# Row maxima of the last attention handed on in halves of a batch, and its exponentials six steps behind instead of ten

## The chip, the cores and the metric

The kernel runs on one core of a Trainium2 chip. Its engines are called PE (TensorE), DVE (VectorE), ACT (ScalarE), POOL (GpSimd) and SP (SyncE, which only issues DMAs here). The metric is device time of one execution in microseconds; lower is better.

## What is computed

Two residual layers over 4 x 512 tokens of 128 channels. Layer 0 (a gated recurrence plus two blocks of windowed attention and feed-forward) is not touched. Layer 1 normalises its input and adds causal attention with 16 heads of 8 channels and a gated feed-forward whose inputs and weights are rounded to 4-bit blocks of 16:

```python
xn = _layernorm(x, axis=-1)
x = x + _L1_attn_ref(xn, ...) + _L1_ffn_ref(xn, ...)

# attention
scores = jnp.einsum('bhtc,bhkc->bhtk', q, k) * scale        # 16 heads of 8 channels
scores = jnp.where(causal, scores, -jnp.inf)
attn = jax.nn.softmax(scores, axis=-1)
out = jnp.einsum('bhtk,bhkc->bhtc', attn, v)
# feed-forward: down(silu(gate(xn)) * up(xn)), each through
xq = fp4_quant_dequant(x)     # blocks of 16 of the last dim: max |x| / 6 as scale, round to the grid
```

## The kernel before

All of it is one program with a hand-written instruction order for every engine. The change lies in its last part, the loop over steps `k` in `range(STEPS)`, which every engine runs in its own version.

**Two passes over the scores.** The softmax of a row needs its maximum. Pass one (`query_scores`, L1383 and L1387) multiplies queries by keys with the queries on the partitions, adds the causal mask with a product against `identb`, and VectorE reduces each row to a negated maximum (L1014, into `nm`). Pass two (`key_scores`, L1407) computes the same scores with the keys on the partitions, in such a way that the product already subtracts the maxima: the packed queries `q_pack` have extra rows that hold them. ScalarE takes the exponential (L662, in the last steps L657), GpSimd clears the part above the diagonal (L446), and TensorE multiplies by the values (`weighted_values`, L1427). A step `k` handles one pair of heads of one batch, 8 steps a batch, 32 (`PAIRS1`) in all; pass two of pair `e` stands in step `k = e + LAG`, with LAG = 10. So steps 0 to 9 have maxima only, 10 to 31 both, 32 to 41 exponentials only, and 5 more drain the rest. Value products of a finished couple of pairs stand three to four steps behind their exponentials.

**The maxima's way from one pass to the other** is the hand-over. After the 8 steps of a batch, GpSimd splits its maxima into three bf16 parts (`maxima_in_parts`, L427 to L433), TensorE transposes them into half of bank pE (`rounded_maxima`, L1470, at the end of step 8, 16, 24, 32), ScalarE copies them to `nmT` (`drain_maxima`, L636, at the start of the next step), and SyncE issues six DMAs of 8 KB into the rows of `q_pack` (L323). TensorE waits for them (`nm_packed`) at the start of step 10, 18, 26, 34.

**The feed-forward in the same steps.** There are 16 token tiles. In each of steps 0 to 7 (`UNITS`) TensorE makes gate and up products of two tiles (L1496, L1497; even tiles into pC, odd ones into pE), ScalarE takes SiLU of the gate (L675), and VectorE multiplies it by up (L994, `up_mul`). A pair of tiles is then quantised over two steps: VectorE's part (`quantise`, from step `QUANT_AT` = 8 on, last operation L780, signal `q_c`), and GpSimd's (`quantised_hidden`, L356, L358, L418), which in GpSimd's order stands ahead of the maxima and of the masks of its step. From step `TILE_AT` = 11 on, TensorE transposes one tile a step within `key_scores` (L1404), and a step later makes its down product within `query_scores` (L1380).

**Banks.** Each of pA, pB, pC, pE holds two banks of 128 x 512. Maxima alternate between pA and pB in the steps with gate and up products, later between pA and pC; exponentials use pB, after step 32 also pA and pC. pE holds value products and every transposed block. The queues run in program order on each engine, and all waits are explicit semaphores. The outputs of a batch (L1456, L1529) stand in steps 22, 30, 38 and 46.

Of the kernel before, what the change touches and what calls it, by code (L numbers as in the profile page):

```python
# [24 lines left out]
H1, DH1 = 16, 8  # L25
# [15 lines left out]
LAG = 10  # L41
# [9 lines left out]
QUANT_AT = UNITS  # L51
# [6 lines left out]
def network(nc, x, Wa, Wx, ba, bx, Lam, wqkv, q_scale, k_scale, wo, ln_g, ln_b, w1, b1, w2, b2,  # L58
# [7 lines left out]
    with ctx:  # L66
# [85 lines left out]
        nmT_bank = pE[0:3 * H1, 1, 0:SEQ // 2].bitcast(bf16)  # L152
# [63 lines left out]
        nm_res = sb("nm_res", [P, TPB, H1])  # L216
        nm_parts = sb("nm_parts", [P, TPB, 3, H1], bf16)
        nmT = sb("nmT", [3 * H1, 2, SEQ], bf16)
# [14 lines left out]
        def max_pair(k, p):  # L233

            return (pA, pC if k >= UNITS else pB)[(3 * k + p) % 2]
# [20 lines left out]
        proj_ps proj_done proj_h proj_r proj_m proj_l pv_zero vaug_zero v1_ps v1_done packed0 packed1 packed2 packed3 packs_set nm_packed0 nm_packed1 nm_packed2 nm_packed3 stored0 stored1 stored2 stored3  # L256
# [11 lines left out]
        def _(sp):  # L268
# [48 lines left out]
            for b in range(BATCH):  # L317

                sp.wait_ge(s("nmT_done"), b + 1)
                for a in range(2):  # L320
                    for k in range(3):
                        row = 64 * a + 8 * k + PARTS
                        sp.dma_start(q_pack[row:row + 1, :, b * SEQ:(b + 1) * SEQ],  # L323
                                     nmT[k * H1 + a:(k + 1) * H1:2, b % 2, :]).then_inc(s(f"nm_packed{b}"), 16)
# [12 lines left out]
        def _(pool):  # L337
# [83 lines left out]
            def maxima_in_parts(b):  # L421

                pool.wait_ge(s("m_done"), 32 * (b + 1))
                if b >= 1:
                    pool.wait_ge(s("nmT_ps"), b)
                src = nm[:, b % 2, :, :]
                pool.tensor_copy(nm_parts[:, :, 0, :], src).then_inc(s("nm_h"), 1)  # L427
                pool.wait_ge(s("nm_h"), b + 1)
                pool.tensor_tensor(nm_res[:, :, :], src, nm_parts[:, :, 0, :], ALU.subtract).then_inc(s("nm_r"), 1)
                pool.wait_ge(s("nm_r"), b + 1)  # L430
                pool.tensor_copy(nm_parts[:, :, 1, :], nm_res[:, :, :]).then_inc(s("nm_m"), 1)
                pool.wait_ge(s("nm_m"), b + 1)
# [4 lines left out]
            for e in range(PAIRS1):  # L437

                if e % 2 == 0 and e // 2 < UNITS:
                    quantised_hidden(e // 2)  # L440
                if e % 8 == 6 and e // 8 + 1 < BATCH:
                    maxima_in_parts(e // 8 + 1)
# [8 lines left out]
        def _(act):  # L451
# [214 lines left out]
            for k in range(STEPS):  # L666
                e = k - LAG
                probs = 0 <= e < PAIRS1
                for i in range(2) if k < UNITS else ():

                    t = 2 * k + i
# [3 lines left out]
                    act.activation(sg[:, i, :], (pC, pE)[i][:, 0, 0:I1], ACT.Silu).then_inc(s("silu_done"), 1)  # L675
                drain_maxima(k)
# [9 lines left out]
        def _(dve):  # L686
# [370 lines left out]
        def _(pe):  # L1057
# [375 lines left out]
            def transposed_values(k):  # L1433

                e = k - LAG
                if e >= 5 and e % 2 == 1 and (e - 5) // 2 < BLOCKS:
# [7 lines left out]
                    pe.wait_ge(s("nmT_done"), min(k // 8, BATCH))  # L1444
# [29 lines left out]
            for k in range(STEPS):  # L1474
# [136 lines left out]
```

## Time and profile before

| | |
|---|---|
| three runs | 752.36, 759.79, 759.38 us; median 759.38 |
| the profiled execution | 757.74 us, of which the profile's span is 756.0 |
| PE busy | 648.7 us (86%), 4633 matmuls |
| DVE busy | 558.3 us (74%) |
| ACT busy | 441.6 us (58%) |
| POOL busy | 329.5 us (44%) |
| mean granted TensorE clock | 0.935 of 2.4 GHz |
| DMA queue | 17132 packets, 6.4% of 16 engines |

Busy time of an engine is the time in its instructions, waits left out. In a timeline row stand the start, the duration, the engine, the line of the program, the operation, what it writes and reads, how many were merged, and in brackets how long the engine stood idle before and what ended that. The chain of waits is followed back from the last instruction; in it "issue" is time in which nothing that the profile shows was waited for, SPq is SyncE's queue. The granted clock is 1.00 at 2.4 GHz and 0.50 at 1.2 GHz; between them it is a mean over a stretch.

### The profile page before, as it was taken

What the parts mean: (1) busy time and instruction counts of PE and PEld (TensorE: products, weight loads), DVE (VectorE), ACT (ScalarE), POOL (GpSimd) and SP (SyncE); (2) the same over time, 40 slices, a digit from 0 to 9 for tenths busy, and PEclk for the clock granted to TensorE, in tenths of its full rate; (3) what the DMA queues carried; (4) which work ended last, traced back from release to release, by engine and by line L of the source; (5) the groups of instructions that cost most, each with busy time, mean ns of one, the idle gap of its engine ahead of it and who ended that gap; (6) DMA issues with size and microseconds to landing.
All of it is one profiled execution on the core that took longest, in us unless ns stands there. A gap on an engine that the chain in (4) does not pass through costs nothing.

```text
span 756.0 us, 12294 instructions
## 1 busy us (share of the span) xinstructions
PE 648.7 (86%) x4633; PEld 371.6 (49%) x4633; DVE 558.3 (74%) x880; ACT 441.6 (58%) x719; POOL 329.5 (44%) x272
## 2 busy tenths in 40 slices
PE   3549999997799958999997889865988999999785
PEld 2126666766444536667766545433432444444232
DVE  5898999997355469999997247785899889857211
ACT  3838899997212258999997213343224556556673
POOL 5444666663003066666663132522004666542341
PEclk9968999999999989999999989996995899999898
DMA  6500000000000000000000000143200000000000
GB/s 183 145 0 2 1 1 1 2 1 1 1 1 0 0 2 1 1 2 2 1 2 1 2 0 1 42 127 93 75 0 4 1 3 2 1 4 2 32 15 15
DMA packets 17190, 14.51 MB, mean 19 GB/s; under 512 B 6210, under 2 KB 15212, under 8 KB 17132
## 3 DMA queue, kind: packets, MB, share of 16 engines
q1 hardware_dynamic: 17132, 13.73, 6.4%
q8 instruction: 37, 0.61, 0.3%
q14 instruction: 21, 0.17, 0.1%
HBM read 6.19 MB, written 1.05 MB: 10 GB/s over the span
## 4 chain that ended last, share of the span: by engine, by line
PE 42%; DVE 6%; issue 5%; ACT 3%; POOL 3%; SPq 1%; DMA 1%; ACTq 0%; POOLq 0%; DVEq 0%
PE pE L1427 5%; PE pB L1407 3%; PE pC L1281 3%; PE pB L1237 2%; PE pE L1320 2%; PE pA L1383 2%; PE pC L1202 1%; PE pA L1213 1%; PE pE L1206 1%; PE pA L1387 1%; SPq L323 1%; PE pB L1291 1%; PE pE L1262 1%; PE pA L1305 1%; PE pA L1306 1%
## 5 line engine op out<-in xcount | busy, mean ns | idle before, releaser
L372 POOL TENSOR_TENSOR arena<-arena 128x512 f32<-128x512 f32 x64 | 85.3, 1354 | 116.8 <-ACT arena L585 63.1
L381 POOL TENSOR_TENSOR rn<-ss,mhalf 128x16 f32<-128x16 f32 x32 | 104.8, 3275 | 14.5 <-DVE ss L869 11.5
L662 ACT ACTIVATE arena<-pB 128x512 f32<-128x512 f32 x132 | 64.2, 525 | 36.5 <-PE pB L1407 36.3
L446 POOL TENSOR_SCALAR_AFFINE_SELECT arena<-arena 128x256 f32<-128x256 f32 (+1 forms) x96 | 45.8, 502 | 81.4 <-ACT arena L662 57.5
L1281 PEld LDWEIGHTS pC<-arena 128*128 128x128 f32 x512 | 60.5, 193 | 17.2 <-ACT arena L545 17.1
L1281 PE MATMUL pC<-arena 128*128 128x128 f32 x512 | 65.9, 282 | 2.7 <-ACT arena L545 2.6
L1237 PE MATMUL pB<-identf,arena 128*128 128x128 f32 x256 | 37.6, 293 | 25.3 <-DVE arena L905 24.5
L1427 PE MATMUL pE<-arena 128*9 128x256 f32 (+2 forms) x640 | 50.5, 394 | 8.5 <-POOL arena L446 4.6
L1014 DVE TENSOR_REDUCE nm<-pA 128x2 f32<-128x1024 f32 (+1 forms) x64 | 51.0, 817 | 7.2 <-PE pA L1387 6.9
L541 ACT ACTIVATE arena<-pB 64x512 f32<-64x512 f32 x64 | 37.9, 592 | 31.0 <-PE pB L1237 30.5
L522 ACT ACTIVATE arena<-pC,b1e_sb 128x512 f32<-128x512 f32 (+1 forms) x24 | 16.4, 683 | 60.0 <-PE pC L1202 60.0
L391 POOL TENSOR_TENSOR rst<-var,mhalf 128x4 f32<-128x4 f32 x8 | 8.1, 1010 | 99.1 <-DVE var L959 99.1
L891 DVE TENSOR_REDUCE mx<-pC 128x8 f32<-128x1024 f32 x32 | 39.2, 1224 | 14.4 <-PE pC L1281 14.3
L1320 PEld LDWEIGHTS pE<-arena 128*64 128x64 f32 x1024 | 32.4, 137 | 28.4 <-ACT arena L577 28.4
L1014 DVE TENSOR_REDUCE nm<-pC 128x2 f32<-128x768 f32 (+3 forms) x48 | 38.1, 815 | 10.4 <-PE pC L1387 10.3
L1237 PEld LDWEIGHTS pB<-identf,arena 128*128 128x128 f32 x256 | 29.6, 149 | 32.3 <-DVE arena L905 32.2
L1320 PE MATMUL pE<-arena 128*64 128x65 f32 x1024 | 36.9, 225 | 7.2 <-ACT arena L577 7.2
L905 DVE TENSOR_TENSOR arena<-arena,rn 128x1024 f32<-128x1024 f32 x32 | 41.5, 1298 | 1.8 <-POOL rn L381 1.8
L585 ACT ACTIVATE arena<-pA 128x1024 f32<-128x1024 f32 x32 | 32.8, 1024 | 16.8 <-PE pA L1306 16.8
L878 DVE TENSOR_TENSOR arena<-arena 128x512 f32<-128x512 f32 x64 | 41.7, 691 | 0.0
L867 DVE TENSOR_REDUCE ss<-arena 128x16 f32<-128x1024 f32 x32 | 38.7, 1208 | 4.1 <-ACT arena L588 4.0
L886 DVE TENSOR_TENSOR arena<-arena 128x1024 f32<-128x1024 f32 x32 | 39.2, 1226 | 2.9
(238 smaller groups left out, 1517.4 us busy)
## 6 DMA issues: line engine op xcount, KB each, us to landing
arena<-arena SPq DMA_DIRECT2D x48, 128.0 KB, 2.4
arena<-wqkv SPq DMA_DIRECT2D x2, 768.0 KB, 5.2
x_tok<-x SPq DMA_DIRECT2D x4, 256.0 KB, 3.9
out<-lru_out SPq DMA_DIRECT2D x4, 256.0 KB, 2.3
arena<-w SPq DMA_DIRECT2D x2, 341.0 KB
rope_sb<-rope SPq DMA_DIRECT2D x1, 512.0 KB, 5.1
arena<-wo SPq DMA_DIRECT2D x2, 256.0 KB
arena<-nmT SPq DMA_DIRECT2D x24, 8.0 KB
```

What stands on the lines that cost most here:

```text
L372: pool.tensor_tensor(ropeA[:, v].rearrange("p (h d) -> p h d", h=HEADS), raw[:, g % 2, v].rearrange("p (h d) -> p h d", h=HEADS), table[:, ...
L381: pool.tensor_tensor(rn[:, g % 2, :], ss[:, g % 2, :], mhalf[:, :], ALU.pow).then_inc(s("rn_done"), 1)
L446: pool.affine_select(v, v, [[0, v.shape[1]], [1, P]], ALU.is_ge, zero, base=0, channel_multiplier=-1).then_inc(s("e_masked"), 1)
L662: act.activation(slot[:, a, lo:hi], pB[:, a, 0:hi - lo], ACT.Exp).then_inc(s("e_done"), 1)
L878: dve.tensor_tensor(ropeB[:, v].rearrange("p (h a d) -> p h a d", h=HEADS, a=2), swapped, table[:, l, n, 1, pos, :].rearrange("p (a d) -> ...
L886: dve.tensor_tensor(qk[:, g % 2, :], ropeA, ropeB, ALU.add).then_inc(s("rope_added"), 1)
L905: dve.tensor_tensor(qk_heads, qk_heads, rn[:, g % 2, :].unsqueeze(2).broadcast_to([P, 2 * HEADS, DH]), ALU.mult).then_inc(s("roped"), 1)
L1014: dve.tensor_reduce(nm[:, b % 2, qt, 2 * r:2 * r + 2], max_pair(k, p)[:, :, lo:hi], AX.X, ALU.max, negate=True).then_inc(s("m_done"), 1)
L1237: mm = pe.transpose(pB[:, k // 4, (k % 4) * P:(k % 4 + 1) * P], qk[:, c % 2, k * P:(k + 1) * P], identf[:, :])
L1281: mm = pe.matmul(dst, q_diag[:, c % 2, w, r, :, :].rearrange("p a q -> p (a q)"), keys, start=False, stop=(r == PAIRS - 1))
L1320: mm = pe.matmul(pE[64 * a:64 * a + 64, w, r * (DH + 1):(r + 1) * (DH + 1)], pT[:, u * P + 64 * a:u * P + 64 * a + 64], vals[:, e % 4, 2 * ...
L1427: mm = pe.matmul(pE[32 * j:32 * j + DH1 + 1, 0, lo:hi], v_aug[:, b * TPB + kt, 4 * hg + j, :], pT1[:, (2 * h + j // 2) % PT_SLOTS, j % 2, ...
```

## The change

- `LAG` is 6. Pass two of pair `e` stands in step `e + 6`: steps 0 to 5 have maxima only, 6 to 31 both, 32 to 37 exponentials only, then 5 more; 43 steps instead of 47.
- The hand-over goes by half batches (`HALVES` = 8, four pairs of heads each, `HH` = 8 maxima columns). Transposes stand at the end of steps 4, 8, ... 32, copies at the start of steps 5, 9, ... 33, waits for the landings at the start of steps 6, 10, ... 34. There are 48 DMAs of 4 KB. GpSimd splits half `g` in pair `e = 4g - 2`, again behind the quantisation, where there is one.
- The 16 gate and up products are spread over six steps (`GATED`): 3, 3, 2, 3, 3, 2. The third of a step stands behind the last scores, ahead of the transposes. The transposes in step 4 wait until the bank of the step's last product is free, and step 5's products wait for ScalarE's copy, which lies in the same bank. ScalarE's copy stands ahead of SiLU.
- The quantisation follows at steps 6 to 21 (`QUANT_AT` = 6), tiles are transposed from step 9 and multiplied from step 10 (`TILE_AT` = 9).
- Waits on banks follow the new steps, the tiles `nm_res`, `nm_parts` and `nmT` are half as large per hand-over, and eight semaphores count the landings instead of four. The outputs stand in steps 18, 26, 34 and 42.

```diff
...
-LAG = 10
+LAG = 6
...
-QUANT_AT = UNITS
+GATED = [[t for t in range(TILES) if t * LAG // TILES == k] for k in range(LAG)] + [[]] * 64
+QUANT_AT = LAG
+HALVES = 2 * BATCH
+HH = H1 // 2
...
-    return (pA, pC if k >= UNITS else pB)[(3 * k + p) % 2]
+    return (pA, pC if k >= LAG else pB)[(3 * k + p) % 2]
...
 for b in range(BATCH):
     pack(b)
-for b in range(BATCH):
-    sp.wait_ge(s("nmT_done"), b + 1)
+for g in range(HALVES):
+    b, half = divmod(g, 2)
+    sp.wait_ge(s("nmT_done"), g + 1)
     for a in range(2):
         for k in range(3):
             row = 64 * a + 8 * k + PARTS
-            sp.dma_start(q_pack[row:row + 1, :, b * SEQ:(b + 1) * SEQ],
-                         nmT[k * H1 + a:(k + 1) * H1:2, b % 2, :]).then_inc(s(f"nm_packed{b}"), 16)
+            sp.dma_start(q_pack[row:row + 1, 4 * half:4 * half + 4, b * SEQ:(b + 1) * SEQ],
+                         nmT[k * HH + a:(k + 1) * HH:2, g % 2, :]).then_inc(s(f"nm_packed{g}"), 16)
 for b in range(BATCH):
     sp.wait_ge(s("out_done"), b + 1)
     sp.dma_start(out[:, b * TPB:(b + 1) * TPB, :], res[:, b % 2, :, :]).then_inc(s(f"stored{b}"), 16)
...
-def maxima_in_parts(b):
-    pool.wait_ge(s("m_done"), 32 * (b + 1))
-    if b >= 1:
-        pool.wait_ge(s("nmT_ps"), b)
-    src = nm[:, b % 2, :, :]
+def maxima_in_parts(g):
+    b, half = divmod(g, 2)
+    pool.wait_ge(s("m_done"), 16 * (g + 1))
+    if g >= 1:
+        pool.wait_ge(s("nmT_ps"), g)
+    src = nm[:, b % 2, :, HH * half:HH * (half + 1)]
-    pool.wait_ge(s("nm_h"), b + 1)
+    pool.wait_ge(s("nm_h"), g + 1)
-    pool.wait_ge(s("nm_r"), b + 1)
+    pool.wait_ge(s("nm_r"), g + 1)
-    pool.wait_ge(s("nm_m"), b + 1)
+    pool.wait_ge(s("nm_m"), g + 1)
-    if e % 2 == 0 and e // 2 < UNITS:
-        quantised_hidden(e // 2)
-    if e % 8 == 6 and e // 8 + 1 < BATCH:
-        maxima_in_parts(e // 8 + 1)
+    u = (e + LAG - QUANT_AT) // 2 - 1
+    if e % 2 == 0 and 0 <= u < UNITS:
+        quantised_hidden(u)
+    if e % 4 == 2 and e // 4 + 1 < HALVES:
+        maxima_in_parts(e // 4 + 1)
...
-    if k % 8 == 1 and 1 <= k // 8 <= BATCH:
-        b = k // 8 - 1
-        act.wait_ge(s("nmT_ps"), b + 1)
-        if b >= 2:
-            act.wait_ge(s(f"nm_packed{b - 2}"), 96)
-        act.activation(nmT[:, b % 2, :], nmT_bank, ACT.Copy).then_inc(s("nmT_done"), 1)
+    if k % 4 == 1 and 1 <= k // 4 <= HALVES:
+        g = k // 4 - 1
+        act.wait_ge(s("nmT_ps"), g + 1)
+        if g >= 2:
+            act.wait_ge(s(f"nm_packed{g - 2}"), 96)
+        act.activation(nmT[:, g % 2, :], nmT_bank, ACT.Copy).then_inc(s("nmT_done"), 1)
...
-    for i in range(2) if k < UNITS else ():
-        t = 2 * k + i
+    drain_maxima(k)
+    for t in GATED[k]:
-        act.activation(sg[:, i, :], (pC, pE)[i][:, 0, 0:I1], ACT.Silu).then_inc(s("silu_done"), 1)
-    drain_maxima(k)
+        act.activation(sg[:, t % 2, :], (pC, pE)[t % 2][:, 0, 0:I1], ACT.Silu).then_inc(s("silu_done"), 1)
...
-    dve.wait_ge(s("nm_l"), b - 1)
+    dve.wait_ge(s("nm_l"), 2 * (b - 1))
...
-        if i >= 2 and k < UNITS:
-            hidden_values(2 * k + i - 2)
-if k == UNITS:
+        for t in GATED[k][i - 1:i] if i >= 1 else ():
+            hidden_values(t)
+if k == LAG:
...
-pe.wait_ge(s("nmT_done"), min(k // 8, BATCH))
+pe.wait_ge(s("nmT_done"), min((k - 1) // 4, HALVES))
...
+def gate_and_up(k, i):
+    for t in GATED[k][i:i + 1]:
+        if t >= 2:
+            pe.wait_ge(s("up_mul"), t - 1)
+        if k > 4:
+            pe.wait_ge(s("nmT_done"), 1)
+        bank = (pC, pE)[t % 2]
+        lhs = xqT[:, t // TPB, (t % TPB) * P:(t % TPB + 1) * P]
+        pe.matmul(bank[:, 0, 0:I1], lhs, wguT[:, 0:I1], start=True, stop=True)
+        pe.matmul(bank[:, 1, 0:I1], lhs, wguT[:, I1:2 * I1], start=True, stop=True).then_inc(s("gu_ps"), 1)
-    if k % 8 == 0 and 1 <= k // 8 <= BATCH:
-        b = k // 8 - 1
-        pe.wait_ge(s("nm_l"), b + 1)
+    if k % 4 == 0 and 1 <= k // 4 <= HALVES:
+        g = k // 4 - 1
+        pe.wait_ge(s("nm_l"), g + 1)
+        if g == 0:
+            pe.wait_ge(s("up_mul"), GATED[k][-1] + 1)
...
-if probs and e % 8 == 0:
-    pe.wait_ge(s(f"nm_packed{e // 8}"), 96)
+if probs and e % 4 == 0:
+    pe.wait_ge(s(f"nm_packed{e // 4}"), 96)
-    if u in (1, 3) and k < UNITS:
-        t = 2 * k + u // 2
-        if t >= 2:
-            pe.wait_ge(s("up_mul"), t - 1)
-        bank = (pC, pE)[t % 2]
-        lhs = xqT[:, t // TPB, (t % TPB) * P:(t % TPB + 1) * P]
-        pe.matmul(bank[:, 0, 0:I1], lhs, wguT[:, 0:I1], start=True, stop=True)
-        pe.matmul(bank[:, 1, 0:I1], lhs, wguT[:, I1:2 * I1], start=True, stop=True).then_inc(s("gu_ps"), 1)
+    if u % 2:
+        gate_and_up(k, u // 2)
-        if k == UNITS and p == 0:
+        if k == LAG and p == 0:
...
-            elif 6 * e + 2 * p + a >= 2:
+            if e == 0:
+                pe.wait_ge(s("m_done"), 4 * LAG)
+            if e < TAIL and 6 * e + 2 * p + a >= 2:
+        gate_and_up(k, 2)
...
```

On TensorE, around the first transposes of maxima. Before (end of step 8; names: pA and pC hold pass one, nm_parts the split maxima):

```order
L1383 MATMUL pA<-arena 128x256 [waits m_done]
L1383 MATMUL pA<-arena 128x256
L1387 MATMUL pA<-mask_sb,identb 128x128 x2
L1470 MATMUL pE<-identb,nm_parts 48x128 [waits nm_l]
L1470 MATMUL pE<-identb,nm_parts 48x128 x3
L1383 MATMUL pC<-arena 128x512 [waits m_done]
L1383 MATMUL pC<-arena 128x512
L1387 MATMUL pC<-mask_sb,identb 128x128 x2
```

After (end of step 4 and start of step 5; L1474 and L1475 are the gate and up products, L1489 the transposes, L1388 and L1392 pass one):

```order
L1474 MATMUL pE<-rope_sb,xs 128x352 [waits up_mul]
L1475 MATMUL pE<-rope_sb,xs 128x352
L1489 MATMUL pE<-identb,nm_parts 24x128 [waits up_mul,nm_l]
L1489 MATMUL pE<-identb,nm_parts 24x128 x3
L1388 MATMUL pB<-arena 128x512 [waits m_done]
L1388 MATMUL pB<-arena 128x512
L1392 MATMUL pB<-mask_sb,identb 128x128 x2
L1474 MATMUL pC<-rope_sb,xs 128x352 [waits nmT_done,up_mul]
```

The transposes now stand between a gate-and-up product in pE, whose multiplication they wait for, and step 5, whose product waits for `nmT_done`.

On GpSimd, from the end of the first split of maxima on. Before (L356, L358 and L418 quantise a pair of tiles, L446 masks exponentials):

```order
L433 TENSOR_TENSOR nm_parts<-nm_res,nm_parts 128x4x16 [waits nm_m]
L356 TENSOR_TENSOR arena<-arena 128x704 [waits q_c]
L358 TENSOR_TENSOR arena<-arena 128x704 [waits q_add]
L418 TENSOR_TENSOR arena<-arena,qsc 128x704 [waits q_sub]
L446 AFFINE_SELECT arena<-arena 128x4x128 [waits e_done]
L446 AFFINE_SELECT arena<-arena 128x2x128 [waits e_done] x2
L446 AFFINE_SELECT arena<-arena 128x4x128 [waits e_done]
L446 AFFINE_SELECT arena<-arena 128x2x128 [waits e_done] x2
```

After (the same operations are L360, L362, L422 and L452; L432 to L438 split the maxima):

```order
L438 TENSOR_TENSOR nm_parts<-nm_res,nm_parts 128x4x8 [waits nm_m]
L452 AFFINE_SELECT arena<-arena 128x4x128 [waits e_done]
L452 AFFINE_SELECT arena<-arena 128x2x128 [waits e_done] x2
L452 AFFINE_SELECT arena<-arena 128x4x128 [waits e_done]
L452 AFFINE_SELECT arena<-arena 128x2x128 [waits e_done] x2
L360 TENSOR_TENSOR arena<-arena 128x704 [waits q_c]
L362 TENSOR_TENSOR arena<-arena 128x704 [waits q_add]
L422 TENSOR_TENSOR arena<-arena,qsc 128x704 [waits q_sub]
L432 CAST nm_parts<-nm 128x4x8 [waits nmT_ps,m_done]
L434 TENSOR_TENSOR nm_res<-nm,nm_parts 128x32 [waits nm_h]
L436 CAST nm_parts<-nm_res 128x4x8 [waits nm_r]
L438 TENSOR_TENSOR nm_parts<-nm_res,nm_parts 128x4x8 [waits nm_m]
```

Masks of two pairs now stand ahead of the first quantisation, and the second split stands right behind it; before, that split stood behind the fourth.

## Rows read from the trace of the kernel before

**Rows 1.** Windows: busy PE, PEld, DVE, ACT, POOL; TensorE clock, DMA share, GB/s
```profile
527.10:563.00 35.90, 34.56 (x178) 16.68 (x178) 31.23 (x48) 8.70 (x17) 0.41 (x2) 0.94 0.17 44
563.00:582.70 19.70, 14.39 (x80) 4.55 (x80) 18.83 (x29) 7.27 (x14) 7.56 (x11) 0.57 0.02 4
582.70:684.60 101.90, 99.45 (x839) 45.36 (x838) 83.13 (x138) 56.96 (x140) 58.88 (x78) 0.95 0.01 2
684.60:703.70 19.10, 19.01 (x193) 7.95 (x196) 14.05 (x21) 13.01 (x28) 5.35 (x12) 1.00 0.00 1
703.70:756.00 52.30, 37.61 (x401) 14.62 (x400) 5.78 (x18) 29.68 (x40) 15.15 (x36) 0.88 0.06 22
```

**Rows 2.** Timeline of TensorE, one gate step (step 4)
```profile
545.46 0.39 PE L1383 MATMUL pA<-arena 64*128 64x512 bf16 x2
...
547.79 0.76 PE L1496 MATMUL pE<-rope_sb,xs 128*128 128x352 f32 x2
...
549.07 0.28 PE L1383 MATMUL pA<-arena 64*128 64x256 bf16 x2
...
549.50 0.39 PE L1383 MATMUL pB<-arena 64*128 64x512 bf16 x2
```

**Rows 3.** Timeline of all engines, from step 8's start
```profile
562.98 0.39 PE L1383 MATMUL pA<-arena 64*128 64x512 bf16 x2 [1.27 <-issue]
...
572.82 0.51 DVE L780 TENSOR_SCALAR arena<-arena 128x704 f32<-128x704 f32 x1
```

**Rows 4.** Chain of waits around step 16: start, us, what
```profile
609.19 1.66 POOL arena L356
...
615.37 0.42 PE pE L1470 x4
...
615.81 0.60 ACT nmT L636
...
619.83 1.93 DMA arena<-nmT
```

**Rows 5.** Timeline of TensorE, starts of steps 11, 12, 15, 16, 18, 20
```profile
576.51 0.61 PE L1383 MATMUL pC<-arena 64*128 64x512 bf16 x2
...
578.99 0.61 PE L1383 MATMUL pA<-arena 64*128 64x384 bf16 x4 [1.00 <-DVE nm L1014]
...
582.69 0.82 PE L1383 MATMUL pA<-arena 64*128 64x512 bf16 x2
...
592.03 1.04 PE L1427 MATMUL pE<-arena 128*9 128x256 f32 x8
...
608.57 0.39 PE L1383 MATMUL pA<-arena 64*128 64x512 bf16 x2
...
621.80 0.39 PE L1383 MATMUL pA<-arena 64*128 64x512 bf16 x2
...
633.82 0.39 PE L1383 MATMUL pA<-arena 64*128 64x512 bf16 x2
```

**Rows 6.** Timeline of TensorE, steps 26, 28, 30 and after 32
```profile
673.42 0.39 PE L1383 MATMUL pA<-arena 64*128 64x512 bf16 x2 [0.63 <-DMA arena<-nmT]
...
684.62 0.39 PE L1383 MATMUL pA<-arena 64*128 64x512 bf16 x2
...
693.43 0.39 PE L1383 MATMUL pA<-arena 64*128 64x512 bf16 x2
...
706.17 0.40 PE L1470 MATMUL pE<-identb,nm_parts 128*48 128x128 bf16 x4
...
713.25 1.47 PE L1427 MATMUL pE<-arena 128*9 128x384 f32 x8 [1.45 <-DMA arena<-nmT]
...
721.06 0.83 PE L1427 MATMUL pE<-arena 128*9 128x384 f32 x8
...
727.65 0.83 PE L1427 MATMUL pE<-arena 128*9 128x384 f32 x8
```

**Rows 7.** Windows, a stretch around step 34's wait
```profile
709.30:716.10 6.80, 5.35 (x34) 1.30 (x32) 0.55 (x2) 2.31 (x3) 1.35 (x3) 0.50 0.24 86
```

More of the change, by code:

```diff
@@ L151, in network @@
         o_tok = take(2 * 512).rearrange("p (s v r d) -> p s v r d", s=2, v=WINS, r=PAIRS)
-        nmT_bank = pE[0:3 * H1, 1, 0:SEQ // 2].bitcast(bf16)
+        nmT_bank = pE[0:3 * HH, 1, 0:SEQ // 2].bitcast(bf16)
         ss = sb("ss", [P, 2, 16])
@@ L215, in network @@
         nm = sb("nm", [P, 2, TPB, H1])
-        nm_res = sb("nm_res", [P, TPB, H1])
-        nm_parts = sb("nm_parts", [P, TPB, 3, H1], bf16)
-        nmT = sb("nmT", [3 * H1, 2, SEQ], bf16)
+        nm_res = sb("nm_res", [P, TPB, HH])
+        nm_parts = sb("nm_parts", [P, TPB, 3, HH], bf16)
+        nmT = sb("nmT", [3 * HH, 2, SEQ], bf16)
         r1 = sb("r1", [P, TPB * H1 // 4])
@@ L255, in network @@
         q_amax q_scaled q_recip q_shrunk q_v q_e q_c q_add q_sub q_out wT_ps wT_done xqT_ps xqT_done
-        proj_ps proj_done proj_h proj_r proj_m proj_l pv_zero vaug_zero v1_ps v1_done packed0 packed1 packed2 packed3 packs_set nm_packed0 nm_packed1 nm_packed2 nm_packed3 stored0 stored1 stored2 stored3
+        proj_ps proj_done proj_h proj_r proj_m proj_l pv_zero vaug_zero v1_ps v1_done packed0 packed1 packed2 packed3 packs_set nm_packed0 nm_packed1 nm_packed2 nm_packed3 nm_packed4 nm_packed5 nm_packed6 nm_packed7 stored0 stored1 stored2 stored3
         gu_ps silu_done up_mul hqT_done down_ps down_added
```

## Prediction

> **What bounds the kernel now.** I read the busy time by stretches first, cut at step boundaries of the last stage [rows 1]. The stage before it is untouched, so only 527.1 to 756.0 us, 228.9 us, can change. With A for steps 0 to 7 (gate and up products), B for 8 to 11, C for 12 to 27, D for 28 to 31 and E for the rest, the reader is to see that TensorE (first column) is busy 34.6 of 35.9 us in A, 99.5 of 101.9 in C, 19.0 of 19.1 in D, but 14.4 of 19.7 in B and 37.6 of 52.3 in E. In B it is VectorE that never rests (18.8 of 19.7) and TensorE runs at a mean clock of 0.57. So A, C and D are as long as TensorE's own instructions, B as long as VectorE's, and E holds TensorE's waits.
>
> Then the order of TensorE's instructions with their start times. The unit of account is the step, from one 64x512 product of L1383 into pA or pC to the next.
>
> **Gate steps.** One of steps 0 to 7 takes 4.04 us (545.46 to 549.50), and one gate-and-up product in it 1.28 (547.79 to 549.07) [rows 2]. Take 1.31 for a product, as the other one of the step is a little longer; a step without its two products is then 4.04 - 2.62 = 1.42 us. The 16 products stay, spread 3, 3, 2, 3, 3, 2 over six steps, and two steps of 1.42 go: **-2.8 us**. A step of three is 1.42 + 3.93 = 5.35 us on TensorE; VectorE needs its present busy 31.23/8 = 3.9 for it [rows 1] and about 0.5 more for the third multiplication, 4.4, so TensorE stays the bound.
>
> **The new hand-over inside the gate steps.** Today the last product of step 7 is followed by 1.27 us in which TensorE waits for SiLU and the multiplication (562.98) [rows 3]. Now the transposes of the first maxima stand behind the third product of step 4 and wait for its multiplication: the same 1.27, moved, **0**. Behind it comes what is new. The hand-over is read from the chain around step 16 [rows 4]: transposes at 615.37, ScalarE's copy at 615.81 for 0.60, six transfers issued by SyncE, the last at 619.83, landed 1.93 us later, at 621.76: 6.4 us from first transpose to landing. In step 5 TensorE spends 0.4 on the transposes, 0.4 on the first scores, then waits until the copy has ended (615.81 + 0.60 - 615.37 = 1.04 after the start, so about 0.3), and needs 4.04 - 0.4 for the rest: 4.75 in all. Step 6 waits for the landing, 6.4 - 4.75 = 1.65. Sum 0.4 + 0.3 + 1.65 = **+2.35 us**.
>
> **Front of the exponentials (now steps 6 to 9, before 8 to 11).** Exponentials join steps 6 and 7, where VectorE sets the length; their scores are hidden under it. But the second hand-over falls here. VectorE ends the rounding of the first hidden pair at 573.33 (572.82 + 0.51), 10.35 after that stretch's first scores at 562.98 [rows 3]. GpSimd then quantises it, and the maxima's four operations stand behind on its queue: from L356 at 609.19 to the transposes at 615.37 these seven take 6.2 us [rows 4]. So the transposes start 10.35 + 6.2 = 16.6 after step 6 begins. Step 10 waits for their landing, at 16.6 + 6.4 = 23.0. Against this stands TensorE's work in step 9 at the low clock: step 11 of before lasted 6.2 (576.51 to 582.69), with 1.0 of waiting, and gets two groups of value products of 1.04 each (the first such group, at the low clock, at 592.03) [rows 5], so 5.2 + 2.1 + 0.4 = 7.7, or 24.3. The stretch takes 19.7 today. Bounds +3.3 and +4.6; since the mean clock is 0.57 there I take nearly the upper one, **+4.3**.
>
> **Feed-forward steps (10 to 25, before 12 to 27).** A clean pair takes 12.02 us (621.80 to 633.82), one with a hand-over 13.23 (608.57 to 621.80), so a hand-over with its GpSimd wait costs 1.2 [rows 5]. Before there were two, and 0.63 of waiting for a landing at 673.42 [rows 6]. Now there are three behind a quantisation (steps 12, 16, 20), and one at step 24, where GpSimd has none left and 0.82 of waiting falls away, 0.4: +1.6 - 0.63 = **+0.95**. The present first two pairs take 25.9 (582.69 to 608.57), because the clock is still low; at full clock they would take 24.0 [rows 5]. Value products now begin four steps earlier against the steps, and it was with them (592.03) that the low clock ended: 0.57 in B and 0.95 in C make 16.9 us of B and the first 10.2 of C at half speed, to about 592.9 [rows 1, 5]. I give back 1.84 and keep 0.5 for a remainder: **-1.3**.
>
> **Combined steps without feed-forward (now 26 to 31, before 28 to 31).** Two more, a pair of 8.8 us (684.62 to 693.43) [rows 6]. In it stand a hand-over at step 28 (0.4) and two landings. With ScalarE still at its exponentials, transposes to landing is longer, 7.08 at step 32 (706.17 to 713.25) [rows 6], against 6.4; I take 6.75. Step 25 is now the last with a down product, as step 27 today, half of the 11.2 from 673.42 to 684.62: it covers 0.35 + 5.6, leaving 0.8. Step 29 is half of 8.8 and covers 0.35 + 4.4, leaving 2.0. Sum 8.8 + 0.4 + 2.8 = **+12.0**.
>
> **Steps with exponentials alone (now 32 to 37, before 32 to 41).** Four go; a pair takes 6.6 us (721.06 to 727.65) [rows 6]: **-13.2**. The last hand-over and its wait at step 34 are there in both.
>
> **Sum.** -2.8 + 2.35 + 4.3 + 0.95 - 1.3 + 12.0 - 13.2 = +2.3 us. The gross gain (-2.8, and 8.8 against 13.2) is 7.2 us, and the extra hand-overs eat it. On the profiled execution's 757.74 us (span 756.0) this makes 760.0. Its run lies 1.6 below the median of the three, 759.38, and above their lowest, 752.36. I say 760.5, half a microsecond towards the median.
>
> The transfers are half as large (4 KB for 8), and 24 more. Whether they are cheaper no row shows; below, an issue could halve with the bytes, above, it stays 0.68 us apart and 1.93 to land. I take the upper end, since 4 KB are nothing beside 1.93 us. The Trainium skill, "DMA: Bandwidth & Descriptors", section "Anatomy of one DMA", says the same against this change: about 2.0 us per transfer are fixed, and the rest goes by bytes. It was fitted for transfers issued by GpSimd, but the 1.93 here agrees; by it the sum would stay as it is.
>
> **Rivals.**
> *The hand-over shrinks with the bytes.* For: each issue describes half the rows. Against: 1.93 us for 8 KB. With 0.34 per issue and 0.97 to land the chain is 6.4 - 1.7 - 0.96 = 3.7: the waits of 1.65, 0.8, 2.0 and the present 1.45 at step 34 [rows 6] go, 5.9 us: 754. Chance 0.13.
>
> *Three products in a step don't fit their two banks.* A bank is free after SiLU and multiplication, 1.27 behind its product [rows 3], and the next product on it comes at least 1.31 + 0.4 later. If VectorE takes its multiplication up to a reduction late, four steps lose 0.5 each: 762.5. Chance 0.1.
>
> *The waits take the clock down (the slower side).* Low clock lasts 27 us today, 16.9 in B and 10.2 in C, and ends with the value products [rows 1, 5]. If it lasts 27 us from step 6 on, 2.7 of it lie beyond the 24.3 and cost 1.35 in place of my 0.5. And around the wait of 1.45 at step 34 lies a stretch at 0.50, 6.8 us long [rows 6, 7]: 3.4 lost. If the waits of 0.8 and 2.0 before steps 26 and 30 bring one such stretch each, the total is 760.0 + 0.85 + 6.8 = 767.7. It decides from the point where the mean clock of steps 26 to 31, today 1.00 [rows 1], falls below 0.8, half of those 31 us at half speed making some 6 us. Against it: the wait of 0.63 at 673.42 brought no fall. The Trainium skill, "TensorE: Matmul & The Clock Gate", section "HAM oscillation", names waits for a DMA between bursts of matmuls as what sends TensorE back to half clock. Chance 0.17.
>
> **How the numbers follow.** The forecast has 0.6, with 756 to 765 of its own. A measurement here can tell about 1% (752 to 767) from no change. The faster side needs the first rival and a smaller +4.3 together, 0.06; slower comes from the clock rival, 0.15; within 1% is the rest, 0.79. The range takes in the first rival and the third: 754 to 768.
>
> **What would show it.** Right: gate steps of 5.35 and 4.04; about 0.3 of waiting for ScalarE's copy and over 1 for a landing before step 6; step 6 to step 10 over 23 us; a wait near 2 us at step 30; 6 steps of exponentials alone, with E near 39 us. Wrong: transposes to landing well under 6 us; GpSimd's maxima not behind its quantisation; a clock below 0.8 in steps 26 to 31.

## The result and the profile after

| | before | after |
|---|---|---|
| median of 20 runs each | 758.93 us | 756.48 us |
| ratio, 95% interval | | 0.9963, 0.9946 to 0.9979 |
| the profiled execution, its span | 757.74 us, 756.0 | 755.27 us, 753.6 |
| mean granted TensorE clock in it | 0.935 | 0.942 |

The change gains 0.37%, 2.5 us. The forecast was 760.5, a loss of some 2 us: the time is inside its range and inside 1%, but the sign was wrong.

On the page of after, the busy times and the clock (in tenths, 40 slices of 18.8 us):

```profile
PE 647.7 (86%) x4649; PEld 373.4 (50%) x4649; DVE 559.4 (74%) x880; ACT 444.7 (59%) x735; POOL 332.6 (44%) x288
...
PEclk9968999999979999999999979996896999999998
```

The engines do nearly the same work as before. What differs is how long TensorE waits and at what clock it runs. The same five stretches as in [rows 1], cut at the steps of after (0, 6, 10, 26, 32):

```profile
528.50:563.30 34.80, 32.00 (x152) 15.41 (x152) 25.87 (x40) 10.24 (x19) 0.91 (x4) 0.94 0.17 46
563.30:586.10 22.80, 16.59 (x111) 5.63 (x111) 20.05 (x32) 12.12 (x26) 10.38 (x18) 0.70 0.01 3
586.10:686.70 100.60, 98.36 (x874) 45.58 (x873) 82.89 (x139) 58.20 (x143) 60.71 (x87) 1.00 0.01 2
686.70:716.10 29.40, 28.01 (x280) 11.34 (x280) 20.66 (x31) 19.46 (x41) 8.76 (x22) 1.00 0.01 2
716.10:753.60 37.50, 25.34 (x282) 11.08 (x280) 4.67 (x14) 18.75 (x26) 9.65 (x24) 0.92 0.08 30
```

Against [rows 1] the stretches are -1.1, +3.1, -1.3, +10.3 and -14.8 us, -3.8 in all. The loop starts 1.4 us later in this execution (528.5 for 527.1). The code ahead of it is the same, and in the profiles of the kernels below it starts between 527.2 and 529.8 where nothing is put ahead of it, so this 1.4 is no part of the change.

TensorE's timeline of after, at the starts of steps 2 to 6, 8 to 10, 12, 14, 24, 26 and 30, at transposes of maxima (L1489) and at the waits after step 32:

```profile
541.04 0.39 PE L1388 MATMUL pA<-arena 64*128 64x512 bf16 x2
...
545.35 0.39 PE L1388 MATMUL pB<-arena 64*128 64x512 bf16 x2 [0.19 <-DVE nm L1019]
...
550.71 0.39 PE L1388 MATMUL pA<-arena 64*128 64x512 bf16 x2
...
557.41 0.38 PE L1489 MATMUL pE<-identb,nm_parts 128*24 128x128 bf16 x4 [1.27 <-DVE arena L999]
557.73 0.39 PE L1388 MATMUL pB<-arena 64*128 64x512 bf16 x2
...
558.57 0.83 PE L1474 MATMUL pC<-rope_sb,xs 128*128 128x352 f32 x2 [0.23 <-ACT nmT L642]
...
563.41 0.39 PE L1388 MATMUL pA<-arena 64*128 64x512 bf16 x2 [1.15 <-DMA arena<-nmT]
...
572.48 0.61 PE L1388 MATMUL pA<-arena 64*128 64x512 bf16 x2 [1.03 <-DVE nm L1019]
...
580.12 0.60 PE L1489 MATMUL pE<-identb,nm_parts 128*24 128x128 bf16 x4 [3.10 <-POOL nm_parts L438]
580.66 0.61 PE L1388 MATMUL pC<-arena 64*128 64x512 bf16 x2
...
586.19 0.39 PE L1388 MATMUL pA<-arena 64*128 64x512 bf16 x2
...
598.24 0.39 PE L1388 MATMUL pA<-arena 64*128 64x512 bf16 x2
...
604.88 0.39 PE L1489 MATMUL pE<-identb,nm_parts 128*24 128x128 bf16 x4 [0.65 <-POOL nm_parts L438]
...
611.18 0.39 PE L1388 MATMUL pA<-arena 64*128 64x512 bf16 x2
...
674.82 0.39 PE L1388 MATMUL pA<-arena 64*128 64x512 bf16 x2
...
686.76 0.39 PE L1388 MATMUL pA<-arena 64*128 64x512 bf16 x2 [0.31 <-DMA arena<-nmT]
...
707.34 0.39 PE L1388 MATMUL pA<-arena 64*128 64x512 bf16 x2 [1.15 <-DMA arena<-nmT]
...
720.96 0.62 PE L1432 MATMUL pE<-arena 128*9 128x256 f32 x8 [1.58 <-POOL arena L452]
...
725.17 0.83 PE L1432 MATMUL pE<-arena 128*9 128x384 f32 x8 [1.91 <-DMA arena<-nmT]
```

Every wait that the prediction places is there: the multiplication (1.27), the copy (0.23) and the landing (1.15) in the gate steps, GpSimd ahead of the second transposes (3.10), GpSimd behind the quantisation (0.65, three times: 604.88, 629.82, 656.49), the landings before steps 26 and 30. But the new waits for the copy and for landings are shorter than priced; only the one at step 34, there in both, is longer (1.91 for 1.45). The chain of waits shows why; first the hand-over in the gate steps and GpSimd's end of the second one, then the hand-over of step 28:

```profile
557.83 0.60 ACT nmT L642
...
560.44 0.57 SPq L327
...
561.67 1.69 DMA arena<-nmT
...
577.61 1.39 POOL arena L422
578.99 0.17 POOL nm_parts L432
...
579.83 0.26 POOL nm_parts L438
...
701.55 0.34 PE pE L1489 x4
701.91 0.60 ACT nmT L642
702.52 0.57 SPq L327
...
705.60 1.69 DMA arena<-nmT
```

An issue of 4 KB takes 0.57 us, and from the start of the last issue to the landing it is 1.69, where it was 1.93 for 8 KB [rows 4], with 0.64 for an issue. From transposes to landing it is 557.41 to 563.36, 5.95 us, and 701.55 to 707.29, 5.74; the prediction had 6.4 and 6.75.

The other difference is the clock. From step 6 to the last outputs, after has the low level only from 570.0 to 583.6, in B, and none around step 34's wait:

```profile
570.00:583.60 13.60, 9.04 (x52) 2.89 (x52) 11.53 (x18) 6.17 (x13) 8.32 (x13) 0.50 0.01 2
...
719.60:727.00 7.40, 4.13 (x48) 1.35 (x48) 0.55 (x2) 4.16 (x7) 2.58 (x6) 1.00 0.21 76
```

The same view of before has the low level twice as long, besides the stretch of [rows 7]:

```profile
565.90:593.20 27.30, 22.82 (x116) 7.75 (x117) 26.23 (x41) 12.52 (x26) 13.83 (x15) 0.50 0.01 3
```

### The profile page after: what moved, and what is told of

Its sections match the earlier page's. It is cut to its first block, busy times and chain, and to the rows that moved or that the text cites. A ratio compares the mean times of both kernels' runs of the same rounds, so it can differ in the third digit from the quotient of the medians.

```text
span 753.6 us, 12396 instructions
## 1 busy us (share of the span) xinstructions
PE 647.7 (86%) x4649; PEld 373.4 (50%) x4649; DVE 559.4 (74%) x880; ACT 444.7 (59%) x735; POOL 332.6 (44%) x288
## 4 chain that ended last, share of the span: by engine, by line
PE 40%; issue 5%; DVE 5%; POOL 4%; ACT 3%; SPq 2%; DMA 1%; ACTq 0%; POOLq 0%; DVEq 0%
PE pE L1432 4%; PE pB L1412 3%; PE pC L1286 3%; PE pB L1242 2%; PE pE L1325 2%; PE pC L1207 2%; SPq L327 2%; PE pA L1218 1%; PE pE L1211 1%; PE pA L1388 1%; PE pB L1296 1%; PE pA L1310 1%; PE pE L1267 1%; PE pA L1311 1%; PE pA L1392 1%
## 5 line engine op out<-in xcount | busy, mean ns | idle before, releaser
L668 ACT ACTIVATE arena<-pB 128x512 f32<-128x512 f32 x156 | 75.6, 524 | 36.6 <-PE pB L1412 36.2
L452 POOL TENSOR_SCALAR_AFFINE_SELECT arena<-arena 128x256 f32<-128x256 f32 (+1 forms) x96 | 46.2, 506 | 94.7 <-ACT arena L668 80.2
L1242 PE MATMUL pB<-identf,arena 128*128 128x128 f32 x256 | 38.0, 296 | 23.6 <-DVE arena L910 22.8
L1432 PE MATMUL pE<-arena 128*9 128x256 f32 (+2 forms) x640 | 48.9, 383 | 5.9 <-POOL arena L452 3.1
L1019 DVE TENSOR_REDUCE nm<-pC 128x2 f32<-128x768 f32 (+3 forms) x52 | 41.3, 815 | 13.9 <-PE pC L1392 13.8
L1412 PE MATMUL pB<-arena 64*128 64x512 bf16 (+2 forms) x220 | 42.9, 316 | 0.8 <-ACT arena L668 0.5
```

The lines of the kernel that those rows point to most:

```text
L452: pool.affine_select(v, v, [[0, v.shape[1]], [1, P]], ALU.is_ge, zero, base=0, channel_multiplier=-1).then_inc(s("e_masked"), 1)
L668: act.activation(slot[:, a, lo:hi], pB[:, a, 0:hi - lo], ACT.Exp).then_inc(s("e_done"), 1)
L1019: dve.tensor_reduce(nm[:, b % 2, qt, 2 * r:2 * r + 2], max_pair(k, p)[:, :, lo:hi], AX.X, ALU.max, negate=True).then_inc(s("m_done"), 1)
L1242: mm = pe.transpose(pB[:, k // 4, (k % 4) * P:(k % 4 + 1) * P], qk[:, c % 2, k * P:(k + 1) * P], identf[:, :])
L1412: mm = pe.matmul(bank[:, lo:lo + w], k_pack[h, r, b * SEQ + kt * P:b * SEQ + (kt + 1) * P], q_pack[h, r, b * SEQ + kt * P:(b + 1) * SEQ], ...
L1432: mm = pe.matmul(pE[32 * j:32 * j + DH1 + 1, 0, lo:hi], v_aug[:, b * TPB + kt, 4 * hg + j, :], pT1[:, (2 * h + j // 2) % PT_SLOTS, j % 2, ...
```

## The experiments

What was to be told apart: is the miss a matter of sizes (shorter hand-overs, a low clock that lies elsewhere), with the mechanisms of the prediction in place? Or does the change gain by something that the sum lacked? And does the clock follow the waits, or the moments at which they fall? Ratios are to the kernel before, measured beside each group of kernels, with 95% intervals. As its median there lies between 758.93 and 759.96, differences between two groups are taken from the ratios.

### Both kernels once more

Unchanged: is the place of the low clock the same in a second execution?

> The kernel before, unchanged, for a second profile. Theory 1 (the sum failed by the sizes of its hand-overs, the clock is a property of the waits): the stretch at 1.2 GHz around step 34 (0.50 from 709.3 to 716.1) is there again, within a microsecond of its place in the steps. Theory 2 (the clock there is chance): it is absent or of another length, and the span differs by about 3 us.

> The changed kernel, unchanged, for a second profile. Theory 1: low clock again from about 559 to 572 us and no second fall before the last outputs; span of the loop 225 us within 1. Theory 2: the low stretches move or one appears around step 34, loop 3 us longer.

Before came to 760.94 us. Its low stretches in the loop are 568.5 to 595.8 and 711.9 to 718.7, as in the first profile plus its later start, and a new one at 729.0 to 732.4. After came to 755.36, with low clock from 570.1 to 583.7 (not from 559 to 572, as the expectation had it) and from 747.6 on, and steps that repeat the first profile to 0.1 us. So the two patterns recur with their kernels, but a stretch may come or go between executions of one of them.

The mean clock of single executions says how much of the gain this is. Of the 68 executions of before that stand beside the experiments, 37 have 0.931 to 0.933 and a median of 760.0 us, and the ten with 0.938 to 0.941 took 755.5 to 758.7, median 757.8. Of the 20 of after, 15 have 0.942 and took 755.3 to 757.2. So a like difference of clock is worth some 2 us within before itself, and by this estimate most of the net gain of 2.5 us is the clock's.

### The parts of the change, one on top of the other

The hand-over by halves alone, with pass two ten steps behind and two gate-and-up products in each of eight steps; then also the products in six steps.

```diff
-LAG = 6
+LAG = 10
+GATE_STEPS = 8          # 6 in the second kernel
-GATED = [[t for t in range(TILES) if t * LAG // TILES == k] for k in range(LAG)] + [[]] * 64
-QUANT_AT = LAG
+GATED = [[t for t in range(TILES) if t * GATE_STEPS // TILES == k] for k in range(GATE_STEPS)] + [[]] * 64
+QUANT_AT = 8
```

> Hand-over by half batches alone: exponentials still ten steps behind, gate and up products two a step over eight steps. Theory 1, from the rows of after: the new hand-over in the gate steps costs 1.9 us (1.27 for the multiplication, 0.35, 0.3), those at steps 12 and 20 1.0 each (0.65 behind GpSimd, 0.35), that at step 28 0.4, the shorter split gives back 0.2 twice, and the waits of 0.63 and 1.45 for landings go, as five steps lie between: +1.9 us, ratio 1.0025. Theory 2 (the clock made the difference): the wait at step 34 is gone and with it its stretch of low clock, 3.4 us: ratio 0.998.

> As halves_lag10, with the 16 gate and up products in six steps (3, 3, 2, 3, 3, 2), the rest at its steps. Theory 1: steps 6 and 7 then hold maxima alone and are as long as VectorE's reductions, 2.9 us each, where 1.42 each is saved on TensorE: 5.8 - 2.8 = +3.0 us against halves_lag10, +4.9 against before, ratio 1.0065. Rival: the compact order is worth 2.8 us by itself: ratio 0.999.

Halves alone: 759.55 us, 1.0004 (0.9992 to 1.0016). In the whole time the new order costs nothing that can be measured. It isn't free: no landing is waited for, with ten steps between the passes, but each gate step takes 4.31 us for 4.05 (0.2 of it a wait for VectorE), the transposes in them wait 0.84, and those behind the quantisation 1.32 once and 0.6 three times. Less low clock meets this: four of the twelve executions have a mean clock of 0.939 and took 758.9 to 759.9, where before took a median of 757.8 at 0.938 to 0.941. So most of the first theory's cost of 1.9 is there, and a gain of clock beside it. With the products in six steps: 763.76 us, 1.0056 (1.0036 to 1.0076), slower. Counted from the loop's start the products are done 3.7 us sooner (34.7 us, 527.46 to 562.18, instead of 38.4, 528.13 to 566.57), but steps 6 and 7, with maxima alone, take 3.1 and 3.5 us, as long as VectorE's reductions, so that step 8 begins 2.9 us later. And in this kernel the low clock lasts longest of all:

```profile
566.20:600.30 34.10, 28.53 (x149) 9.65 (x145) 31.57 (x48) 13.22 (x27) 15.53 (x23) 0.50 0.01 2
```

So of the three parts, in this order, only the last one, exponentials six steps behind, earns anything: by the ratios 7.1 us. Between the two profiles it is 7.3: 3.4 from step 6 to the first step with a tile's down product (26.2 us, 562.18 to 588.35, against after's 22.8), where the two steps with maxima alone are gone; 2.3 in the feed-forward steps (102.8 us, 588.35 to 691.18, against 100.6), whose clock is now 1.00 throughout; and 1.8 in the rest, the steps with exponentials alone less the waits for landings.

### GpSimd splits the maxima ahead of its quantisation

```diff
-                if e % 2 == 0 and 0 <= u < UNITS:
-                    quantised_hidden(u)
                 if e % 4 == 2 and e // 4 + 1 < HALVES:
                     maxima_in_parts(e // 4 + 1)
+                if e % 2 == 0 and 0 <= u < UNITS:
+                    quantised_hidden(u)
```

> The changed kernel with GpSimd's split of the maxima ahead of its quantisation instead of behind it (four places: steps 8, 12, 16, 20). Theory 1 (GpSimd's order costs the hand-over): the waits of 3.10 and three times 0.65 ahead of the transposes go; of the 3.10 about half comes back in step 9, whose products then run at the low clock for longer. Together 3.4 to 5.0 us less than the changed kernel, ratio to before 0.990 to 0.992. Rival: the quantisation, now 1.1 us later, holds up the transposes of the hidden tile in step 9, 13, 17, 21: no gain, 0.996.

755.05 us, 0.9935 (0.9920 to 0.9950), by the ratios 2.1 us under after where 3.4 to 5 were expected; the two intervals overlap at their edges. The wait of 3.10 is gone, but VectorE is late next, in the same step 9:

```profile
577.71 0.61 PE L1388 MATMUL pC<-arena 64*128 64x512 bf16 x2
...
580.78 0.61 PE L1388 MATMUL pA<-arena 64*128 64x384 bf16 x4 [1.59 <-DVE nm L1019]
...
585.30 0.49 PE L1388 MATMUL pA<-arena 64*128 64x512 bf16 x2
```

Steps 6 to 9 take 21.66 us (563.64 to 585.30) instead of 22.78, and three hand-overs wait 0.38 for VectorE in place of 0.65 for GpSimd. In its profile all of it (755.36 us, after's has 755.27) was lost again to a low-clock stretch that after does not have, with 5.89 us of TensorE's work in it:

```profile
720.40:727.20 6.80, 5.89 (x38) 1.44 (x36) 0.55 (x2) 2.65 (x3) 1.35 (x3) 0.50 0.23 83
```

### Two DMAs for a hand-over in place of six

The three parts of a row lie 8 rows apart in `q_pack`, so one DMA can carry them. Tried on after and on before.

```diff
-for k in range(3):
-    row = 64 * a + 8 * k + PARTS
-    sp.dma_start(q_pack[row:row + 1, 4 * half:4 * half + 4, b * SEQ:(b + 1) * SEQ],
-                 nmT[k * HH + a:(k + 1) * HH:2, g % 2, :]).then_inc(s(f"nm_packed{g}"), 16)
+row = 64 * a + PARTS
+sp.dma_start(q_pack[row:row + 17:8, 4 * half:4 * half + 4, b * SEQ:(b + 1) * SEQ],
+             nmT[a:3 * HH:2, g % 2, :]).then_inc(s(f"nm_packed{g}"), 16)
```

> The changed kernel with each hand-over in two DMAs of three rows (12 KB) instead of six of one row. Theory 1 (the chain is made of six issues, 0.57 each, and 1.69 to land): transposes to landing falls from 5.95 to about 3.9, and the waits for landings of 1.15 (step 6), 0.31 (26), 1.15 (30) and 1.91 (34) go, 4.5 us: ratio to before 0.990 to 0.991. Rival: an issue costs by its rows, 1.7 for three, and the chain stays at 5.6 or more: 0.996.

> The kernel before with each hand-over in two DMAs of three rows (24 KB). Its waits for landings are 0.63 at step 26 and 1.45 at step 34, and the latter lies in the stretch at 1.2 GHz, 6.8 us long. Theory 1 (the stretch comes from these waits): 2.1 us and the low stretch's 3.4 go, ratio 0.993. Theory 2 (the stretch comes from the wait of 1.57 for the value products ahead of it, whatever the landing does): 2.1 us only or less, ratio 0.997, and a low stretch around step 34 stays.

On after 753.09 us, 0.9911 (0.9897 to 0.9926), by the ratios 3.9 under after. On before 755.09, 0.9934 (0.9913 to 0.9954), 4.9 under before. SyncE's queue by line, in after, in after with two DMAs, and in before with two (the smallest, median and largest ns of an issue):

```profile
L327 SPq DMA_DIRECT2D arena<-nmT x48: 572/573/681, 558.4 to 723.4; - x48
```

```profile
L326 SPq DMA_DIRECT2D arena<-nmT x16: 697/698/843, 559.9 to 721.0; - x16
```

```profile
L322 SPq DMA_DIRECT2D arena<-nmT x8: 697/699/848, 567.6 to 709.0; - x8
```

An issue of 4 KB takes 0.57 us, of 12 or of 24 KB 0.70: what counts is how many there are. Six in a row last 3.8 us, two 1.5. With two, after has no wait for a landing left; the one before step 6 turns into a shorter one for the gate multiplication:

```profile
564.55 0.39 PE L1387 MATMUL pA<-arena 64*128 64x512 bf16 x2 [0.79 <-DVE arena L998]
```

The waits for landings (1.15 less the 0.79, 0.31, 1.15 and 1.91) make 3.7 us, and the loop is 3.4 shorter in the profile (221.6 us for 225.0). So the first rival of the prediction named the waits that a short hand-over takes away, but not what shortens it: fewer issues, not fewer bytes.

On before the ratio is the first theory's, its reason only in part. The waits of 0.63 and 1.45 are gone, and a low stretch around step 34 stays, half as long (717.3 to 720.8). The wait of 1.57 at 708.85, which the second theory held to be its cause, has full clock behind it. In its profile the loop is 4.0 us shorter (224.9 for 228.9), and by estimate these waits make 2.1 of it, the shorter stretch 1.0 (half of the work in it, 3.5 us for 5.35), and the products of the last outputs 1.0, which run at full clock here (1.16 us at 748.61) and at half in before (2.07 from 750.22 on).

### Both

> Both edits, the split ahead of the quantisation and two DMAs per hand-over. Theory 1: they act at different steps and add, 8 to 9.5 us less than the changed kernel: ratio to before 0.984 to 0.986. Rival: what one saves the other's wait takes (the landing before step 10): 0.990.

749.21 us, 0.9862 (0.9844 to 0.9880), by the ratios 7.7 us under after, a little less than the 8 to 9.5 expected. It is 1.7 more than the two gains by themselves (2.1 + 3.9). The clock goes the same way: the stretch at 720.4 to 727.2 of the kernel with GpSimd's order alone isn't there, that in B is 13.7 us long for the 17.1 with two DMAs alone, and the one over the last outputs (747.4 on in after) would begin at 747.6, when this kernel has ended.

```profile
719.00:727.00 8.00, 7.39 (x81) 3.44 (x78) 1.24 (x3) 6.36 (x9) 2.74 (x6) 1.00 0.27 98
```

### The loop moved by a few microseconds

Transposes of a constant stand ahead of step 0 and nothing else changes: 4, 8 and 16 in after, 8 in before. They took 1.0, 1.9 and 3.6 us (528.24 to 531.82 for the sixteen).

```diff
+for i in range(8):
+    pe.transpose(pA[:, 1, (i % 4) * P:(i % 4 + 1) * P], identf[:, :], identf[:, :])
```

> The changed kernel with the same eight transposes ahead of step 0. Theory A: a low stretch appears in steps 32 to 37, where the waits are 1.58 and 1.91, and costs up to 3.4: the time rises by 2 to 5 us. Theory B: none, and it rises by 2.

> The kernel before with eight further 128x128 transposes of identf into pA ahead of step 0 (their result is overwritten), so that every step starts some 2 us later. Theory A (whether a wait of 1.5 us takes the clock down depends on the moment at which it falls): the stretch at 1.2 GHz around step 34, 6.8 us long unshifted, becomes shorter or goes, and the time rises by less than the 2 us put in, 0 to 1. Theory B (the waits themselves decide): the same stretch at the same steps, time up by 2.

> The kernel after with four 128x128 f32 transposes of a constant put ahead of step 0, into a half bank that the first product overwrites; eight of them took 1.94 us, so these take about 1.0. What is computed stays the same. Theory (where the low clock lies hangs on the moment at which the waits fall): the loop is not simply 1.0 us longer; the stretches at 0.50 end or begin elsewhere than in the kernel after (570.0 to 583.6, 747.4 on) by more than the shift, or a stretch appears or goes, and the time lies anywhere between 755 and 760 us. Rival (the clock follows the waits alone, whatever their moment): the same stretches, all 1.0 later, the loop 1.0 longer than 225.1 us, 757.5 us.

> As with four transposes, but sixteen, 3.9 us. Theory (moment): stretches at 0.50 other than those of the kernel after, moved by 3.9; the time is not 3.9 above it; with eight the loop grew by some 3.2 us for 1.9 put in, so anywhere from 757 to 763 us. Rival (waits alone): the same stretches 3.9 later, the loop 229.0 us, 760.4 us.

| kernel | put in, us | median, us | ratio, interval | low clock behind the loop's first steps, us |
|---|---|---|---|---|
| after | 0 | 756.48 | 0.9963 (0.9946-0.9979) | 570.0-583.6, 747.4 on |
| after | 1.0 | 755.99 | 0.9953 (0.9935-0.9971) | 559.0-562.4, 569.2-586.3, 722.8-726.3, 750.2 on |
| after | 1.9 | 758.89 | 0.9989 (0.9974-1.0004) | 561.3-564.7, 571.6-588.6, 725.2-728.6, 752.5 on |
| after | 3.6 | 757.64 | 0.9976 (0.9963-0.9988) | 567.0-587.5, 724.0-727.4, 751.3 on |
| before | 0 | 758.93 | 1 | 565.9-593.2, 709.3-716.1, 750.2 on |
| before | 1.9 | 760.04 | 1.0015 (0.9999-1.0030) | 566.5-597.3, 716.7-727.0, 757.7 on |

The same instructions have the low clock elsewhere. The times alone would not show it. Against after's ratio 1.0 us made -0.8, 1.9 made +2.0 and 3.6 only +1.0, but single differences of 1 us are within the intervals, and the sixteen win some of their 3.6 back at once: a low stretch lies over the start of every loop (525.6 to 532.4 in after, 526.0 to 532.8 with sixteen), the transposes lie in it, and the first step takes 5.8 us for 7.1. So the evidence is the place of the low stretches in the profiles, and it recurs: 15 of after's 20 executions have a mean clock of 0.942, none of the 32 with transposes has it. The windows of the kernel with eight:

```profile
561.30:564.70 3.40, 3.40 (x12) 1.47 (x11) 1.14 (x2) 0.46 (x1) 0.00 (x0) 0.50 0.02 6
571.60:588.60 17.00, 12.81 (x76) 3.81 (x78) 14.82 (x22) 8.02 (x16) 8.54 (x13) 0.50 0.01 3
725.20:728.60 3.40, 3.40 (x26) 1.08 (x18) 0.00 (x0) 2.21 (x3) 0.85 (x2) 0.50 0.02 6
```

The last one stands behind the same wait for GpSimd as in after, which is as long there and has full clock behind it (720.96):

```profile
725.02 0.96 PE L1432 MATMUL pE<-arena 128*9 128x256 f32 x8 [1.58 <-POOL arena L452]
```

In before with eight, the stretch around step 34 was to become shorter or go. It came later and longer: it begins 1.1 us behind the step's first product (716.7), where in before it begins 4.0 us ahead of it (709.3, 713.25), and lasts 10.2 us instead of 6.8:

```profile
715.64 0.83 PE L1427 MATMUL pE<-arena 128*9 128x384 f32 x8 [2.47 <-DMA arena<-nmT]
```

So a wait of 1.6 us has a fall behind it in one kernel and none in another, and the rival, that the waits alone make the pattern, is out. That the moment decides is the reading that fits; no run shows what in the moment it is. Executions of one kernel differ in the same way: of ten of after with eight transposes, the three with a mean clock of 0.943 took 756.6 to 757.2 us and the seven with 0.936 to 0.939 took 758.5 to 759.7.

## Why the prediction was wrong

The stretches, in us, with A, B, C, D and E as in the prediction (the landing before step 26 was priced in D and falls at the end of C; the terms for C are +0.95 and -1.3):

| | forecast | measured | miss | of it hand-over | of it clock |
|---|---|---|---|---|---|
| A | -0.45 | -1.1 | -0.65 | -0.6 | -0.4 |
| B | +4.3 | +3.1 | -1.2 | | -1.3 |
| C | -0.35 | -1.3 | -0.95 | -0.6 | -0.5 |
| D | +12.0 | +10.3 | -1.7 | -1.65 | |
| E | -13.2 | -14.8 | -1.6 | +0.5 | -2.7 |
| sum | +2.3 | -3.8 | -6.1 | -2.3 | -4.9 |

The last two columns are estimates worked out from rows, and 1.1 of the other sign are left over. Hand-over in A: waits of 0.23 and 1.15 for 0.3 and 1.65. In C: a pair with one takes 12.94 us (598.24 to 611.18), 0.9 over a clean one and not 1.2, three times, and the 0.31 for the landing comes in. In D: 1.15 for 0.8 + 2.0. In E: 1.91 before step 34 for 1.45. The clock's part is half of TensorE's busy time in the stretches that are gone. In A it is the low stretch over the loop's start, which reaches 3.8 us into the loop instead of 4.6 (528.56 to 532.40, 527.16 to 531.76); after with two DMAs has 4.6 as well, so this isn't the change's.

**Right.** The gate steps take 5.36 and 4.31 us (545.35 to 550.71, 541.04 to 545.35) for 5.35 and 4.04 (0.19 of the 4.31 is a wait for VectorE), the transposes wait 1.27. In B the bottleneck is the one named: GpSimd's four operations stand behind its quantisation, the second transposes start 16.7 us after step 6 (563.41 to 580.12) for 16.6. E has lost four steps. The chain over SyncE ends the steps before 6, 26 and 30. Of the signs named for a right forecast, two fell short: step 6 to step 10 took 22.78 us for over 23, and the wait at step 30 was 1.15 for near 2.

**Wrong, first: "Whether they are cheaper no row shows; ... I take the upper end".** The hand-over was priced by one with twice the bytes, and in D by a middle (6.75) with step 32's, in which ScalarE is busy. It measured 5.95 and 5.74. The Trainium skill, "DMA: Bandwidth & Descriptors", section "Anatomy of one DMA", has a fixed cost of about 2.0 us, and so did not speak for less; the measured times from the start of the last issue to the landing are 1.69 us at 4 KB, 1.93 at 8 and, in before with two DMAs, 2.17 at 24, so they do grow with the bytes here, slowly. Nor did the first rival's halving come: 1.69, and issues 0.61 apart, are far nearer to the upper bounds (1.93 and 0.68) than to the lower ones (0.97 and 0.34). Each of four or five waits was a few tenths too long, 2.3 us together, which alone would have turned +2.3 into 0.

**Wrong, second: "The last hand-over and its wait at step 34 are there in both", and "-1.3" for the clock.** The wait is there in both, the low clock around it isn't. Of the stretch of [rows 7] TensorE is busy 5.35 us, so some 2.7 were to be had. In B and C, the forecast had the low clock at 16.9 us of B and a remainder; it lasted 13.6 and ended 2.6 us before step 10 at 586.19. What the sum held fixed was worth more than the net of all its other terms. Why after has full clock there no run shows, and it is luck in part: moved by 1.0, 1.9 or 3.6 us, it has a low stretch of 3.4 us at this place in each profile (722.8, 725.2, 724.0).

**The rivals.** The third had the clock change sides, but only as a loss: two more low stretches before steps 26 and 30. These steps ran at 1.00. By the Trainium skill, "TensorE: Matmul & The Clock Gate", section "HAM oscillation", waits for a DMA between bursts of matmuls send the clock down. Those of its example are longer than any for a DMA here. The traces here don't bear it out: before's low stretch begins at 709.3, ahead of the wait of 1.45 for the DMA (711.8 to 713.25) and behind one of 1.57 for ScalarE that ends at 708.5; after's 1.91 for the DMA in the same place has full clock, and so have three waits of 1.51 to 1.57 for GpSimd in before (718.83, 725.42, 739.44). The second, three products in two banks, did not come: step 3, with three of them, takes the 5.36 us above. The outcome lies at the lower edge of the forecast's own 756 to 765.

```profile
708.47 0.62 PE L1427 MATMUL pE<-arena 128*9 128x256 f32 x8 [1.57 <-ACT xs L620]
```

## What to carry to other kernels

When a tuned pipeline is cut shorter at the price of more, smaller hand-overs, price the hand-over by its pieces (copy, issues, landing) and each piece by its own row, and ask first how many DMAs it needs: their number set its length here, not their bytes. Where net effects are a few tenths of a per cent and TensorE's clock is below 1.00 in places, count each low-clock stretch that exists as something that may go as well as come, and widen the range to both sides by half of its busy time. To tell a real gain from such luck, compare executions of like mean clock, and move the loop by a microsecond or two and measure again.

## What was not expected of the hardware

- The low clock moves when nothing but the start of the loop does: with the same instructions 1.9 us later there are four low stretches for two, one of them behind a wait (1.58 us) that has full clock behind it otherwise.
- An issue on SyncE's queue takes 0.57 us for 4 KB from four rows, 0.64 for 8 KB, 0.70 for both 12 KB and 24 KB.
- GpSimd's four operations on the maxima take 1.10 us (578.99 to 580.09) on 32 columns, and took 1.27 on 64 (614.06 to 615.33 in the chain of before): most of their length doesn't go with the width.
